# Grouped-query attention probabilities: f16 halves, DMA transposes and f16 mixing in place of TensorE transposes and f32 mixing

### What is the reference?

```python
HIDDEN, NUM_HEADS, NUM_KV_HEADS, HEAD_DIM = 256, 16, 4, 128
# per sequence, per key head g and each of its 4 query heads h:
q = rope(rms_norm(x @ wq));  k = [k_ctx, rope(rms_norm(x @ wk))];  v = [v_ctx, x @ wv]
probs = softmax(q @ k.T + causal_mask)        # 128 x 256
mixed = probs @ v                             # 128 x 128
x = x + sum over h of mixed @ wo[h]
```

### What does the change do?

The reciprocal is applied twice, once on ScalarE into an f16 high half and once on VectorE into the f16 remainder. The halves have one buffer, in the space of the feed-forward's weights. Two DMA transposes, issued from SyncE's queue, turn them into one of two buffers. The values are kept as f16 halves as well, and the mix is three f16 products for each half of the keys. The projection takes over a wait that the transposes had. The queries are transposed into bank 6 instead of bank 5, so they no longer wait for the reader of the mix. The output weights' loads share semaphores with earlier loads and wait for those. All five lists of calls are in a new order.

```diff
-        self.pT, self.qT, self.mix = kv.take([P, 2, W1], F32), kv.pair([P, W1]), kv.take([P, W1], F32)
+        first, self.qT, self.mix = kv.pair([P, 2 * REP, S]), kv.pair([P, W1]), kv.take([P, W1], F32)
+        self.halves = Bump(c.ffn_home).pair([P, REP, KEYS])
...
+        self.pT = [first, [w.take([P, 2 * REP, S], F16), Bump(c.ctx_raw).take([P, 2 * REP, S], F16)]]
...
+    def dve_value(self, dve, n):
+        b, own, _, bank = self.JOBS[n]
+        dve.wait_ge(self.s_vhi, n // 2 + 1)
+        self.low(self.v[b][1][:, own, :], self.c.bank(bank), self.v[b][0][:, own, :], 1.0 / WS, self.s_v)
...
-    def pool_probs(self, pool, u):
-        pool.wait_ge(self.s_rinv, u + 1)
-        p = self.probs[u % 2]
-        self.c.nc.gpsimd.tensor_tensor(p, p, self.rinv.unsqueeze(2).to_broadcast([P, REP, KEYS]), ALU.mult).then_inc(self.s_p, 1)
-
-    def pe_transpose(self, pe, u, i, ffn):
...
-        for h in range(REP):
-            ins = c.nc.tensor.transpose(c.bank(self.P_BANKS[i])[:, h * S:(h + 1) * S], self.probs[u % 2][:, h, i * S:(i + 1) * S],
-                                        c.ident[:, :])
-        ins.then_inc(self.s_pT, 1)
-
-    def act_probs(self, act, u, i):
-        act.wait_ge(self.s_pT, 2 * u + i + 1)
...
-        self.c.nc.scalar.copy(self.pT[:, i, :], self.c.bank(self.P_BANKS[i])).then_inc(self.s_pread, 1)
+    def wait_transposed(self, engine, u):
+        engine.wait_ge(self.s_pT[u % 2], 32 * (u // 2 + 1))
+
+    def act_probs_hi(self, act, u, ffn):
+        act.wait_ge(self.s_rinv, u + 1)
+        if u:
+            self.wait_transposed(act, u - 1)
+        else:
+            act.wait_ge(ffn.s_o, B * ffn.UNITS)
+        for h in range(REP):
+            ins = self.c.nc.scalar.activation(self.halves[0][:, h, :], self.probs[u % 2][:, h, :], ACT.Copy, scale=self.rinv[:, h:h + 1])
+        ins.then_inc(self.s_phi, 1)
+
+    def dve_probs_lo(self, dve, u):
+        dve.wait_ge(self.s_phi, u + 1)
+        if u:
+            self.wait_transposed(dve, u - 1)
+        for h in range(REP):
+            ins = self.c.nc.vector.scalar_tensor_tensor(out=self.halves[1][:, h, :], in0=self.probs[u % 2][:, h, :],
+                                                        scalar=self.rinv[:, h:h + 1], in1=self.halves[0][:, h, :],
+                                                        op0=ALU.mult, op1=ALU.subtract)
+        ins.then_inc(self.s_plo, 1)
+
+    def sp_transpose(self, sp, u, part, cross):
+        sp.wait_ge((self.s_phi, self.s_plo)[part], u + 1)
+        if u >= 2:
+            sp.wait_ge(self.s_c, u - 1)
+        else:
+            sp.wait_ge(cross.s_o, cross.UNITS)
+        sp.dma_start_transpose(self.pT[u % 2][part], flat(self.halves[part])).then_inc(self.s_pT[u % 2], 16)
 
     def pe_mix(self, pe, u):
         b, g = divmod(u, KVH)
-        pe.wait_ge(self.s_pread, 2 * u + 2)
+        self.wait_transposed(pe, u)
         self.wait_values(pe, b, 1)
-        pe.wait_ge(self.s_qlo, min(u + 3, self.UNITS))
...
+        pT = [p.rearrange("p (h i) s -> p h i s", i=2) for p in self.pT[u % 2]]
         for i in range(2):
-            ins = self.c.nc.tensor.matmul(self.c.bank(self.C_BANK), self.v[b][:, i, g * HD:(g + 1) * HD], self.pT[:, i, :],
-                                          start=i == 0, stop=i == 1, skip_group_check=True)
+            ins = split_product(self.c.nc, self.per_head(self.C_BANK), [v[:, i, g * HD:(g + 1) * HD] for v in self.v[b]],
+                                [p[:, :, i, :] for p in pT], i == 0, i == 1)
```

More of the change, by code:

```diff
@@ L135, in __init__ @@
         self.late = sb("keys_and_tables", [P, 1840], F32)
-        self.ffn_w = Bump(sb("ffn_weights", [P, 6 * SLOT // 4], F32)).take([P, 6 * SLOT], F8)
+        self.ffn_home = sb("ffn_weights_then_probs", [P, 6 * SLOT // 4], F32)
+        self.ffn_w = Bump(self.ffn_home).take([P, 6 * SLOT], F8)
         self.cols = sb("columns", [P, COLS], F32)
@@ L158, in __init__ @@
         self.s_loaded = [self.sem(f"slot_loaded{i}") for i in range(SLOTS)]
-        self.s_whole = [self.sem(f"whole_loaded{i}") for i in range(len(WHOLE))]
+        self.s_whole = [self.sem(f"whole_loaded{i}") for i in range(len(VALUES + WO))]
         self.s_whi, self.s_wlo, self.s_w8 = (self.sem("weights_" + t) for t in ("hi", "lo", "rounded"))
@@ L1134, in __init__ @@
         self.s_s, self.s_max, self.s_exp = (sem("gqa_" + t) for t in ("scores", "max", "exp"))
-        self.s_rinv, self.s_p = sem("gqa_reciprocal"), sem("gqa_probs")
-        self.s_pT, self.s_pread = (sem("gqa_probs_" + t) for t in ("T", "read"))
+        self.s_rinv = sem("gqa_reciprocal")
+        self.s_phi, self.s_plo = (sem("gqa_probs_" + t) for t in ("hi", "lo"))
+        self.s_pT = [sem(f"gqa_probs_transposed{i}") for i in range(2)]
         self.s_c, self.s_cread, self.s_o = (sem("gqa_mixed" + t) for t in ("", "_read", "_projected"))
@@ L1759, in _ @@
         c.load_piece(sp, WV + 3)
+        c.load_piece(sp, WQ[0])
         c.load_piece(sp, WK + 3)
-        c.load_piece(sp, WQ[0])
         c.load_piece(sp, WQ[1])
+        c.load_piece(sp, WQ[2])
+        c.load_piece(sp, WO[2])
+        ret.load_weights(sp)
+        c.load_piece(sp, FFN_IN)
         c.load_piece(sp, WQ[3])
[L1764 to L1773, removed]
         c.load_tables(sp)
@@ L1921, in _ @@
-        cross.pe_mix(pe, 1)
-        cross.pe_transpose(pe, 2)
-        cross.pe_scores(pe, 4)
-        cross.pe_project(pe, 1)
-        cross.pe_mix(pe, 2)
-        cross.pe_transpose(pe, 3)
-        cross.pe_queries(pe, 5)
+        cross.pe_scores(pe, 4)
+        cross.pe_transpose(pe, 2)
+        cross.pe_mix(pe, 1)
+        cross.pe_project(pe, 0)
+        cross.pe_queries(pe, 6)
+        cross.pe_scores(pe, 5)
+        cross.pe_transpose(pe, 3)
+        cross.pe_mix(pe, 2)
+        cross.pe_project(pe, 1)
@@ L1928, in _ @@
+        gqa.pe_job(pe, 0, cross, ffn)
         cross.pe_project(pe, 2)
         cross.pe_mix(pe, 3)
-        cross.pe_scores(pe, 5)
+        cross.pe_transpose(pe, 4)
+        cross.pe_scores(pe, 6)
         cross.pe_project(pe, 3)
-        cross.pe_queries(pe, 6)
-        cross.pe_transpose(pe, 4)
+        cross.pe_queries(pe, 7)
+        cross.pe_mix(pe, 4)
+        cross.pe_transpose(pe, 5)
+        ffn.pe_x(pe, 0, cross)
+        ret.pe_total(pe, cross)
         gqa.pe_keys(pe, 0)
-        ffn.pe_x(pe, 0, cross)
@@ L2009, in _ @@
+        gqa.pe_job(pe, 6, cross, ffn)
+        gqa.pe_queries(pe, 4, ffn)
+        gqa.pe_scores(pe, 2)
+        gqa.pe_transpose_queries(pe, 3, ffn)
+        gqa.pe_job(pe, 7, cross, ffn)
+        gqa.pe_mix(pe, 0)
+        gqa.pe_queries(pe, 5, ffn)
         gqa.pe_scores(pe, 3)
+        gqa.pe_project(pe, 0, ffn)
+        gqa.pe_transpose_queries(pe, 4, ffn)
+        gqa.pe_keys(pe, 6)
         gqa.pe_mix(pe, 1)
-        gqa.pe_queries(pe, 5, ffn)
-        gqa.pe_transpose(pe, 2, 0, ffn)
-        gqa.pe_transpose_queries(pe, 4)
@@ L2135, in _ @@
         c.hi(act, GK)
+        c.hi(act, GV)
+        cross.act_exp(act, 4)
+        cross.act_mix(act, 1)
+        cross.act_probs(act, 2)
+        cross.act_job(act, 13)
+        cross.act_job(act, 15)
+        gqa.act_weight(act, 0, cross)
+        gqa.act_weight(act, 1, cross)
+        gqa.act_weight(act, 2, cross)
+        cross.act_probs(act, 3)
+        cross.act_mix(act, 2)
+        cross.act_queries(act, 6)
+        cross.act_exp(act, 5)
+        gqa.act_key_squares(act, 0)
         cross.act_mix(act, 3)
-        c.hi(act, GV)
-        gqa.act_weight(act, 0, cross)
-        cross.act_exp(act, 5)
+        gqa.act_weight(act, 3, cross)
         cross.act_probs(act, 4)
+        cross.act_exp(act, 6)
+        cross.act_job(act, 14)
+        cross.act_queries(act, 7)
+        cross.act_mix(act, 4)
+        ffn.act_round_x(act, 0)
+        cross.act_probs(act, 5)
         gqa.act_keys(act, 0, cross)
-        ffn.act_round_x(act, 0)
-        cross.act_queries(act, 6)
         ffn.act_gate(act, 0, 0)
@@ L2197, in _ @@
-        gqa.act_squares(act, 1, cross)
+        moe.act_weight(act, 1, cross)
+        moe.act_weight(act, 2, cross)
+        gqa.act_x(act, 0)
+        ffn.act_round_out(act, 1)
+        gqa.act_squares(act, 0, cross)
+        gqa.act_key_squares(act, 4)
+        ret.act_x(act, 1)
         moe.act_weight(act, 3, cross)
-        gqa.act_keys(act, 4, cross)
-        ffn.act_round_out(act, 1)
         gqa.act_value(act, 5, cross)
-        gqa.act_queries(act, 0)
-        moe.act_weight(act, 8, cross)
@@ L2204, in _ @@
-        moe.act_weight(act, 7, cross)
-        ret.act_x(act, 1)
-        gqa.act_squares(act, 2, cross)
         ret.act_v(act, 1)
         ret.act_qk(act, 1)
+        gqa.act_squares(act, 1, cross)
+        moe.act_weight(act, 4, cross)
+        gqa.act_queries(act, 0)
+        gqa.act_keys(act, 4, cross)
+        moe.act_weight(act, 5, cross)
+        moe.act_weight(act, 6, cross)
+        moe.act_weight(act, 7, cross)
+        gqa.act_squares(act, 2, cross)
         gqa.act_exp(act, 0, 0)
+        ret.act_square(act, 1)
```

(146 more changed lines are left out.)

604 lines of the change are left out of this document (249 added, 355 removed).

### What does the profiler show before the change?

One profiled execution on the slowest core, in us unless ns is written; L12 is line 12 of the kernel. 1 busy time (PEld: TensorE's weight loads), 2 busy tenths in 40 slices (PEclk: granted clock), 3 DMA queues, 4 the chain that ended last, 5 costly groups with the idle time before them and its releaser, 6 DMA issues.

```text
span 250.0 us, 5381 instructions; the slowest of 8 cores (230.1 to 250.0 us)
## 1 busy us (share of the span) xinstructions
PE 226.8 (91%) x1960; PEld 175.6 (70%) x1960; DVE 175.2 (70%) x362; ACT 155.8 (62%) x424; POOL 101.4 (41%) x118
## 2 busy tenths in 40 slices
PE   0699999999989999758999999999999999989991
PEld 0447778889967997424876766577697879669980
DVE  2568987887868789899667684556747743687683
ACT  2877678988989795977774667665485441312220
POOL 6300109224840525167964499634482041111310
PEclk9999999999999999988888888888888888888887
DMA  7997898993009455191000014006400000000000
GB/s 129 301 347 249 240 349 290 310 311 142 0 3 246 156 154 186 32 261 44 3 1 3 0 35 156 0 0 169 151 0 3 0 3 0 0 3 3 21 4 21
DMA packets 8665, 27.02 MB, mean 108 GB/s; under 512 B 1088, under 2 KB 1856, under 8 KB 8512
## 3 DMA queue, kind: packets, MB, share of 16 engines
q1 hardware_dynamic: 8640, 26.68, 34.7%
HBM read 26.42 MB, written 0.26 MB: 107 GB/s over the span
## 4 chain that ended last, share of the span: by engine, by line
PE 72%; issue 10%; DVE 6%; POOL 5%; ACT 3%; DMA 2%; SPq 0%; DVEq 0%; POOLq 0%
PE ps L76 11%; PE ps L77 11%; PE ps L78 11%; PE ps L1489 7%; PE ps L1505 7%; PE ps L675 6%; PE ps L1471 3%; PE ps L535 3%; PE ps L657 3%; DMA columns<-in_columns 2%; PE ps L1033 2%; PE ps L1392 2%; PE ps L993 2%; DVE x_residual L1722 2%; PE ps L298 1%
## 5 line engine op out<-in xcount | busy, mean ns | idle before, releaser
L76 PE MATMUL ps<-xT_parts,oss_weights_then_experts 128*128 128x128 f16 x184 | 35.2, 232 | 0.0
L78 PE MATMUL ps<-xT_parts,oss_weights_then_experts 128*128 128x128 f16 x184 | 35.2, 232 | 0.0
L77 PE MATMUL ps<-xT_parts,oss_weights_then_experts 128*128 128x128 f16 x184 | 35.2, 232 | 0.0
L1687 POOL TENSOR_TENSOR retention_then_experts<-gqa_weights,retention_then_experts 128x512 f16<-128x512 f32 (+1 forms) x10 | 10.1, 1011 | 41.9 <-ACT retention_then_experts L1681 41.9
L270 DVE SCALAR_TENSOR_TENSOR oss_weights_then_experts<-staging_ring,oss_weights_then_experts 128x768 f16<-128x768 f32 (+1 forms) x23 | 23.8, 1041 | 2.6 <-ACT oss_weights_then_experts L259 2.6
L288 POOL TENSOR_TENSOR small<-small,neghalf 128x1 f32<-128x1 f32 x12 | 6.7, 561 | 44.9 <-DVE small L283 44.9
L259 ACT ACTIVATE oss_weights_then_experts<-staging_ring 128x768 f16<-128x768 f32 (+1 forms) x23 | 20.7, 916 | 2.9 <-PE ps L675 2.4
L1722 DVE SCALAR_TENSOR_TENSOR x_residual<-ps,retention_then_experts,x_residual 128x256 f32<-128x256 f32 x34 | 16.4, 484 | 7.2 <-PE ps L78 5.8
L1456 POOL TENSOR_TENSOR oss_keys_values_then_gqa<-oss_keys_values_then_gqa,keys_and_tables 128x1024 f32<-128x1024 f32 x8 | 17.0, 2126 | 10.1 <-DVE keys_and_tables L1451 10.1
L76 PEld LDWEIGHTS ps<-xT_parts,oss_weights_then_experts 128*128 128x128 f16 x184 | 19.2, 104 | 1.2 <-DVE work L508 1.0
L628 POOL TENSOR_TENSOR work<-work,small 128x512 f32<-128x512 f32 x8 | 10.1, 1256 | 24.1 <-DVE small L623 24.1
(11 more groups left out here) (258 smaller groups left out, 716.2 us busy)
## 6 DMA issues: line engine op xcount, KB each, us to landing
staging_ring<-in_piece SPq DMA_DIRECT2D x22, 512.0 KB, 9.0
staging_ring<-in_piece SPq DMA_DIRECT2D x17, 384.0 KB, 4.2
gqa_weights<-in_piece SPq DMA_DIRECT2D x8, 512.0 KB, 8.2
oss_weights_then_experts<-in_piece SPq DMA_DIRECT2D x4, 512.0 KB, 8.7
gqa_weights<-in_ret_weights SPq DMA_DIRECT2D x1, 1024.0 KB, 19.2
x_residual<-in_x SPq DMA_DIRECT2D x2, 128.0 KB, 2.9
ctxT_raw<-in_piece SPq DMA_DIRECT2D x1, 256.0 KB, 4.4
out<-x_residual SPq DMA_DIRECT2D x2, 128.0 KB, 1.7
```

The source lines that it names most:

```text
L76: nc.tensor.matmul(out, a[0], b[0], start=start, stop=False, skip_group_check=True)
L77: nc.tensor.matmul(out, a[0], b[1], start=False, stop=False, skip_group_check=True)
L78: return nc.tensor.matmul(out, a[1], b[0], start=False, stop=stop, skip_group_check=True)
```

### How fast was the old version?

| | before |
|---|---|
| time, median of 3 | 255.55 us (254.75 to 257.57) |
| span of the profiled execution (core 5, the slowest) | 250.0 us |
| TensorE busy | 226.8 us, 91% |
| VectorE busy | 175.2 us, 70% |
| ScalarE busy | 155.8 us, 62% |
| GpSimd busy | 101.4 us, 41% |
| share of TensorE in the chain that ended last | 72% |
| granted TensorE clock, core 5 / core 2 | 0.894 / 0.985 |
| spans of the cores | 230.1 to 250.0 us |

### Faster or slower?

Run time went down by 5.6%.

| | before | after |
|---|---|---|
| first comparison, median | 255.15 us (254.39 to 257.57) | 245.03 us (240.07 to 260.09) |
| ratio, executions without a fallen clock of the changed kernel | | 0.944, interval 0.938 to 0.949 |
| profiled execution: span | 250.0 us | 247.0 us |
| TensorE busy / VectorE busy | 226.8 / 175.2 us | 216.5 / 194.2 us |
| ScalarE busy / GpSimd busy | 155.8 / 101.4 us | 160.4 / 88.3 us |

The kernel is 5.6% faster by this ratio, and 4.0% by the two medians. A core's granted clock can drop to 0.81 between 108 and 124 us and stay there, so that its mean is near 0.89; in this comparison the profile of before had four such cores, and three of the six executions of the changed kernel (240.07 to 241.39 us) had none, while its profiled one had two. So the ratio sets executions without a fall against the kernel before, whose profile has one.

The account below looks back on a forecast made before the run. TensorE was taken to bound the grouped-query stage; 8.4 us from transposes and 4.2 us from the mix made 12.6 us off the path, of which 8 to 9 us would remain after waits, giving 247 us, range 238 to 262.

Parts of the forecast that it names:

- TensorE bounds the grouped-query stage: Grouped-query stage: TensorE busy for all of 160 to 170 us and 91% of the span, so its queue sets the end.
- the granted clock of 0.81: Grouped-query stage, 160 to 170 us: the clock at which TensorE was read as busy throughout.
- 12.6 us of TensorE work go away: Grouped-query stage: transposes and mix together take 12.6 us of TensorE work off the path.
- 8.4 us for the transposes: Probabilities' f32 transposes leave TensorE: sixteen halves at 0.53 us each, 8.4 us.
- 4.2 us for the mix: Mix: f32 at 2.10 us a unit becomes six f16 products, 1.58 us; eight units give back 4.2 us.
- VectorE and ScalarE have room: Grouped-query stage: both can take the added work, 1.6 us a unit on VectorE, as much on ScalarE less two copies.
- 8 to 9 us of the gain remain: Grouped-query stage: DMA transposes overlap in part, waits take some of the 12.6 us, and 8 to 9 us remain.
- A subtraction was put at 0.35 to 0.45 us: VectorE, 32 added subtractions over 256 elements: 0.35 to 0.45 us each, estimated from 768 elements in 1.04 us.
- A TensorE microsecond is a microsecond of the path: Grouped-query stage: TensorE's queue sets the end, so all 12.6 us of its removed work count as path.
- The DMA transposes: Two of 256 KB per unit, set against a plain transfer's 4.4 us; run serially, a unit costs about 10.4 us.
- the rival: DMA transposes take 6 us, none overlap, a unit costs 13.6 us: about 272 us; slower by over 1% had 0.20.
- The new order moves the start by a microsecond or two: New order of calls and loads: may move the stage's start by a microsecond or two either way.

### Why was the prediction right in its number, and wrong in its sum?

**The main cause of the measured outcome is the granted clock.** A kernel is measured on its slowest core. In the first profile of the kernel before that was a core whose clock stood at 0.81 from 110 us on: its span was 250.0 us, while cores of the same execution with full clock ended at 230.1 to 232.2 us. The changed kernel fell less often: in three of its six executions in the first comparison (248.68 to 260.09 us), while the three others took 240.07 to 241.39 us. Side by side on one further chip, before fell in six of seven executions (252.15 us the median of all) and the changed kernel in none of four (241.08 us). Where no core falls, the change is slower: 243.61 against 239.45 us on one chip (ratio 1.015, interval 1.005 to 1.024), and 241.08 against 233.75 us, a single execution, on the other. The prediction of 247 us, and 245.03 us measured, lie together because a gain that it did not name stood in for one that did not come; that the two are of one size is luck.

Point by point:

- *TensorE bounds the grouped-query stage.* Right: before, it worked 68.79 us of the 69 us from 137 to 206 us even at full clock. But the forecast read the granted clock of 0.81 as a property of the stage. It was one of the execution and the core, and the largest term: about 18 us on a core of 250 us.
- *12.6 us of TensorE work go away, 8.4 us for the transposes and 4.2 us for the mix.* Nearly right (sixteen times 0.53 us is 8.5 us). TensorE's busy time fell by 10.3 us on the profiled cores and by 9.1 us on a core at full clock.
- *VectorE and ScalarE have room, and 8 to 9 us of the gain remain.* This is the step that failed. A subtraction was put at 0.35 to 0.45 us and took 0.51 us in the mean of the profiled core; with 32 of them and four new low halves of the values, VectorE's busy time rose from 50.41 to 66.18 us of the same 69 us, and TensorE's 7.3 us became idle time. Leaving out 24 of the 32 subtractions, 12.3 us of VectorE, brought the kernel from about 1.5% above before to 0.9% below it (two chips), some 5.7 us. So VectorE's added work is the largest cost that the runs show at full clock, but not the only one: the chain of waits in that stretch, with no line of TensorE among its largest, held 27.4 us of GpSimd, most of it the preparation of the next queries, 17.1 us of VectorE and 3.0 us of DMA. No run changed that part of GpSimd's work, so its price stays open. On cores whose clock fell, TensorE is slower and still makes most of the chain (56.3 us of 69), and there the spans did shrink, by 3 to 4 us (249.3 to 250.0 before, 245.2 to 247.0 after), less than half of the forecast.
- *A TensorE microsecond is a microsecond of the path.* Only in part, even in the kernel before. Without 48 of its 64 transposes, cores of the same clock (0.964 and 0.966) took 232.75 instead of 235.0 us, 2.3 us for about 5.1 us of work (an estimate from 6.3 us at 0.81). Cores with a fallen clock took 245.0 instead of 249.7 us, 4.7 us for those 6.3 us.
- *The DMA transposes: 4.4 us each, 6 us as the way to be slower.* They took 3.1 to 3.6 us (medians), and the rival did not come about. They stand in the loop of a unit, as one buffer of halves makes the next scaling wait for them, but leaving out VectorE's subtractions moved the time with all of them in place.
- *The new order moves the start by a microsecond or two.* Too small. It delays the first sequence: its cross-attention result is added at 77.0 instead of 70.2 us, its retention at 112.5 instead of 103.7 us (cores at a clock of 0.97). The second sequence is as early as before (137.2 and 137.7 us), so the end moved less. And the order is worth far more than that: the new mechanism put into the old order took 268.33 us where before took 241.68 us.

What stays open is why the changed kernel keeps its clock. TensorE's work in the probabilities does not decide it, as far as it was changed: 48 products more left three of four executions without a fall, 48 transposes less left none of six. In the profiles the fall came at 108 to 110 us in the old order and at 122 to 124 us in the changed kernel, each time before the first exponentials (123.6 and 134.3 us on those cores). Up to there the two kernels differ in their order of calls and loads and in little else, so the order is the likely cause; the new order with the old probabilities was not run.

### What carries over to other kernels?

On all eight cores, look at the granted clock of every core of several executions before explaining a difference in time, and compare cores of equal clock with each other; a ratio can be 0.944 on one chip and the same change 1.5% slower where no clock falls. When work moves from a full engine to one that has 25% free in its stage, count the busy time that the second will have in that same stage: 50 of 69 us and 16 more is full. Then look at the chain of waits as well: here it also ran through an engine that was busy for less than half of the stage. A mechanism with longer latency has to be measured with its calls in an order made for it; put into the old order it cost 26.7 us here.

### What was not expected of the hardware?

- Cores fell in pairs (0 and 1, 2 and 3, and so on), and not always both pairs of a die: in the kernel before with fewer transposes, cores 0 and 1 stayed at 0.989 while 2 and 3 stood at 0.893.
- Two cores with the same instructions, in one execution, both returned from a pause of TensorE at 0.50, and one went on at 1.00, the other at 0.81 for more than 90 us. Elsewhere the clock went from 1.00 to 0.81 during the pause (at 108 to 110 us), or some 8 us after it, with TensorE at work (at 122 to 124 us).
- The same kernel took 239.45, 241.68, 252.15 and 255.15 us as the median on four occasions, 6.6% apart; the spans of cores that kept a clock of 0.98 or more stayed within 230 to 234 us. The clock is most of it, not all: the longest span was 250.0 us in the first profile and in the execution of 252.15 us, and nothing on record says where the 3 us between 252.15 and 255.15 us went.
- A DMA transpose of 128x1024 f16 values from SBUF to SBUF landed in 3.1 to 3.6 us (medians), less than the 4.4 us of the plain 256 KB load of before.
